# Score matmuls in four column strips, and scores alternating with values tile by tile

**Profile.** How to read it: one execution, slowest core, us unless ns; L and a number is a source line. 1 busy time by engine, 2 the same in 40 slices (tenths; PEclk the granted TensorE clock), 3 DMA queues, 4 the chain that set the end, 5 groups by cost and what they waited for, 6 DMA issues and landing times. The chain is left out here.

```text
span 11670.5 us, 371828 instructions
## 1 busy us (share of the span) xinstructions
PE 11323.6 (97%) x135154; PEld 4566.6 (39%) x135154; DVE 10517.9 (90%) x10586; ACT 10532.2 (90%) x7639; POOL 5865.1 (50%) x3135
## 2 busy tenths in 40 slices
PE   5799999999899999999989999999998999999998
PEld 3333333333333333333333333333333333333334
DVE  7799999999899999999989999999998999999997
ACT  5799999999899999999979999999998999999996
POOL 4355555555355555555535555555554555555553
PEclk9899999999999999999999999999999999999999
DMA  8211111111211111111121111111111111111112
GB/s 268 73 36 34 36 35 35 36 35 35 67 34 36 35 35 36 34 36 36 34 66 34 36 35 35 36 35 35 36 51 50 34 36 36 34 36 36 34 36 85
DMA packets 326818, 531.75 MB, mean 46 GB/s; under 512 B 40015, under 2 KB 282198, under 8 KB 319958
## 3 DMA queue, kind: packets, MB, share of 16 engines
q1 hardware_dynamic: 326750, 530.76, 13.8%
HBM read 437.70 MB, written 92.91 MB: 45 GB/s over the span
## 5 line engine op out<-in xcount | busy, mean ns | idle before, releaser
L749 DVE TENSOR_TENSOR arena<-scores,arena 128x834 f32<-128x834 f32 x10240 | 10052.3, 1022 | 929.6 <-PE scores L677 733.7
L829 POOL TENSOR_TENSOR arena<-arena 128x834 f32<-128x834 f32 x3072 | 5747.5, 1871 | 5532.4 <-ACT arena L806 5532.4
L800 ACT ACTIVATE arena<-arena 128x2502 f32<-128x2502 f32 (+1 forms) x3584 | 7780.3, 2185 | 0.0
L696 PE MATMUL acc<-arena,values 128*9 128x208 f32 (+1 forms) x106496 | 5961.4, 341 | 1.6 <-ACT arena L800 1.6
L677 PE MATMUL scores<-queries,keys 75*128 75x512 bf16 (+1 forms) x26624 | 5918.9, 343 | 6.1 <-ACT arena L762 5.5
L696 PEld LDWEIGHTS acc<-arena,values 128*9 128x9 f32 x106496 | 2281.2, 89 | 3165.1 <-issue 1592.3
L677 PEld LDWEIGHTS scores<-queries,keys 75*128 75x128 bf16 x26624 | 2019.7, 98 | 3508.6 <-issue 1449.1
L806 ACT ACTIVATE arena<-scores 128x834 f32<-128x834 f32 x3072 | 2663.9, 867 | 737.8 <-PE scores L677 737.3
L656 PE MATMUL scores<-ident,nat 128*128 128x128 f32 x384 | 59.9, 326 | 181.3 <-ACT arena L760 93.6
L233 POOL TENSOR_TENSOR arena<-nat,arena 128x1024 bf16<-128x1024 f32 x52 | 110.7, 2130 | 144.3 <-ACT arena L315 144.3
L789 ACT COPY attended_sb<-acc 105x209 f32<-105x209 f32 x512 | 168.0, 328 | 5.8 <-PE acc L696 5.8
(11 more groups left out here) (79 smaller groups left out, 748.8 us busy)
## 6 DMA issues: line engine op xcount, KB each, us to landing
keys<-qk_pieces SPq DMA_DIRECT2D x1536, 156.0 KB
queries<-qk_pieces SPq DMA_DIRECT2D x1536, 39.1 KB
values<-values SPq DMA_DIRECT2D x512, 117.0 KB, 4.9
qk_pieces<-arena SPq DMA_DIRECT2D x13, 3072.0 KB, 15.0
values<-arena SPq DMA_DIRECT2D x26, 1152.0 KB, 7.1
nat<-in_adj SPq DMA_DIRECT2D x16, 1663.5 KB, 17.1
attended<-attended_sb SPq DMA_DIRECT2D x1024, 7.3 KB
attended<-attended_sb SPq DMA_DIRECT2D x1024, 7.3 KB
```

The costliest lines, as they stand in the source:

```text
L696: last = nc.tensor.matmul(acc[32 * c:32 * c + VC, b, 0:w], values[b][:, t * VC:(t + 1) * VC], e[:, CHS[c]:CHS[c + 1]], start=(k == 0), sto ...
L749: nc.vector.tensor_tensor(xd[:, path.buffer(b, t), :], scores[:, path.slot(t), 0:W], bias[:, t, :], ALU.add).then_inc(biased, 1)
L800: nc.scalar.activation(e, e, ACT.Exp).then_inc(exped, 1)
L829: nc.gpsimd.tensor_tensor(e[:, :], e[:, :], bias[:, t, :], ALU.mult).then_inc(factored, 1)
```

**Starting point.**

- time, median of 3 runs (lowest to highest): 11680.18 us (11669.21 to 11687.5)
- span of the profiled execution: 11670.5 us
- TensorE matmul busy: 11323.6 us (97%), 135154 instructions
- TensorE weight loads busy: 4566.6 us (39%), 135154 instructions
- VectorE busy: 10517.9 us (90%)
- ScalarE busy: 10532.2 us (90%)
- GpSimd busy: 5865.1 us (50%)

**Computes.**

```python
h = jnp.maximum(_layernorm(x, axis=-1), 0.0)      # 3327 x 128
q = (h @ Wq.T).reshape(d, n, 8)                   # d = 128, n = 3327
k = (h @ Wk.T).reshape(d, n, 8)
v = (h @ Wv.T).reshape(d, n, 8)
a = jnp.einsum('dnh,dmh->dnm', q, k) * d ** (-0.5) + adj + adj
a = softmax(a, axis=2)
out = jnp.einsum('dnm,dmh->dnh', a, v).reshape(n, 8 * d)
x = x + out @ Wo.T
```

**Patch.** Each score matmul, which wrote all 128 keys of a tile for one segment of the queries, becomes four matmuls of 32 keys each, with the same queries streamed to each of four column strips; they write the same PSUM slot in four groups of 32 partitions. And TensorE's order becomes: the scores of one tile, nine steps ahead, then the values of one tile.

```diff
+QR = P // CH
...
                 for a, w in SEGS:
-                    last = nc.tensor.matmul(scores[:, path.slot(t), a:a + w], keys[b][:, t * P:(t + 1) * P],
-                                            queries[b][:, a:a + w], start=True, stop=True)
+                    for c in range(CH):
+                        last = nc.tensor.matmul(scores[QR * c:QR * (c + 1), path.slot(t), a:a + w],
+                                                keys[b][:, t * P + QR * c:t * P + QR * (c + 1)],
+                                                queries[b][:, a:a + w], start=True, stop=True,
+                                                tile_position=(0, QR * c))
                 last.then_inc(scored, 1)
...
             with pe.Fori(0, HALF - 1) as pair:
-                for s in range(0, len(steps), 2):
-
-                    for nxt in (s + AHEAD, s + AHEAD + 1):
-                        if nxt < len(steps):
-                            score(pair, *steps[nxt])
-                        else:
-                            score(pair + 1, *steps[nxt - len(steps)])
-                    for b, k in steps[s:s + 2]:
-                        weigh(pair, b, k)
-            for s in range(0, len(steps), 2):
-                for nxt in (s + AHEAD, s + AHEAD + 1):
+                for s, (b, k) in enumerate(steps):
+                    nxt = s + AHEAD
                     if nxt < len(steps):
-                        score(HALF - 1, *steps[nxt])
-                for b, k in steps[s:s + 2]:
-                    weigh(HALF - 1, b, k)
+                        score(pair, *steps[nxt])
+                    else:
+                        score(pair + 1, *steps[nxt - len(steps)])
+                    weigh(pair, b, k)
+            for s, (b, k) in enumerate(steps):
+                if s + AHEAD < len(steps):
+                    score(HALF - 1, *steps[s + AHEAD])
+                weigh(HALF - 1, b, k)
```

**Forecast.** TensorE bounds the attention before, ScalarE after: 20.0 us plus 0.3 us for hand-over gives 20.3 us a batch. (21.37 - 20.3) x 512 = 548 us less, so 11,130 us, range 10,950 to 11,500.

**After the run.** New time over old: 0.9215, so faster.

The changed kernel took 10,768.15 us (median; 10,765.48 to 10,769.97) beside 11,683.84 us for the kernel before in the same comparison: a ratio of 0.9215, 95% interval 0.9202 to 0.9228.

The account below looks back on a forecast made before the run.

Parts of the forecast that it names:

- The main cause, as forecast: In TensorE's attention rounds, about 0.125 us, twice a round, goes at full-width/strip block changes; strips for both make it nearly free.
- TensorE bounds the kernel before: In the attention before the change, TensorE sets the pace: 0.82 us a tile, 21.37 us a batch of 26 tiles.
- ScalarE becomes the limit: In the changed attention, ScalarE bounds at 20.0 us a batch, ahead of VectorE at 19.6 us; TensorE no longer bounds.
- the size of ScalarE's floor: ScalarE's time per attention batch without waits: it idled 1.39 us a batch, so it could go at 20.0 us.
- the hand-over through three slots: Allowance for ScalarE, VectorE and TensorE handing on through only three slots: 0.3 us more, giving 20.3 us a batch.
- The issue of more instructions does not limit: On TensorE in the attention, the doubled number of score instructions was not expected to set the pace.
- the prediction's case of 0.80 us a tile: If the doubled number of score instructions holds TensorE at some 0.80 us a tile, the kernel takes 11,400 us.
- The strongest way to a slower kernel: TensorE's 0.125 us belongs to bf16/fp32 passages, occurring twice as often: about 13,370 us; chance of slower by over 0.2%: 0.16.

**Why the prediction was right in its direction and wrong in its size.**

**The main cause, as forecast: TensorE lost 0.125 us at every change between a full-width block and a strip block, and with scores and values in strips of the same width it loses nearly nothing.** Blocks that started 0.82 us apart with 0.695 us of columns start 0.70 to 0.71 us apart with the same columns; a batch of 26 tiles fell from 21.37 to 19.60 us, and 512 batches make 906 of the 916 us. With the strips alone, in the old order of two tiles of scores and two of values, the kernel took 10,791.75 us, ratio 0.9244. That shows that it was not the passage between bf16 and fp32 work, which was still there as often, and not the finer alternation, which added some 25 to 35 us. Whether the time goes in emptying the array or in a weight load that is no longer made ahead, the runs leave open. With the scores in two strips of 64 keys and the values in strips of 32 the cost was all there, 0.13 us a passage, and the kernel took 11,781.88 us, ratio 1.0092: what counts is that both kinds of block divide the array alike.

The Trainium skill, page "TensorEngine Tiling (Array Packing)", section "Key Properties", says that changing the tiling mode, as against the tile, drains TensorE. The traces agree in so far as each change costs time and none is seen without one; the page gives no duration, and here one change measured 0.12 to 0.13 us, at 1.2 GHz as at 2.4 GHz. The page "TensorE: Matmul & The Clock Gate", section "Measured speedup vs the span model", states 2.38 times for three column strips with 512 columns each; here, in a steady stream, four strips of 32 keys gave a tile's scores in 0.35 us, the time of one strip's 834 columns (0.348 us), so the overlap of four was all but complete.

**TensorE bounds the kernel before: right.** With half of ScalarE's main exponentials left out, the kernel before took 11,675.87 us, ratio 0.9994. VectorE's work was not cut there, so that it was no limit stays argued from its idle time.

**ScalarE becomes the limit: right.** With the same exponentials left out, the changed kernel took 10,518.11 us in place of 10,768.15 us, and VectorE then ran without a break, at 19.12 us a batch.

**The step that failed: the size of ScalarE's floor.** The prediction took as ScalarE's floor the batch less its idle time, 21.37 - 1.39 = 20.0 us, added 0.3 us for the hand-over through three slots, and got 20.3 us a batch and 11,130 us. Measured were 19.60 us. By the rows of the changed kernel the floor is about 19.3 us, 0.7 us lower than predicted, and 512 times 0.7 us are some 360 us: the whole of the 362 us by which the forecast was off. The 0.3 us for the hand-over came true.

The floor was mis-sized because idle time in the profile does not hold all that a wait costs. ScalarE in the kernel before, an exponential of three tiles and the next instruction, which waits for scores:

```profile
5007.13 2.28 ACT L800 ACTIVATE arena<-arena 128x2502 f32<-128x2502 f32 x1
5009.64 0.87 ACT L806 ACTIVATE arena<-scores 128x834 f32<-128x834 f32 x1 [0.23 <-PE scores L677]
```

and in the changed kernel, where it does not wait:

```profile
5104.85 2.30 ACT L800 ACTIVATE arena<-arena 128x2502 f32<-128x2502 f32 x1
5107.03 0.88 ACT L806 ACTIVATE arena<-scores 128x834 f32<-128x834 f32 x1
```

From start to start it is 2.51 us with the wait and 2.18 us without. The wait cost 0.33 us, of which the profile called 0.23 us idle: an instruction that waits for nothing starts about 0.1 us before the end of the one ahead, and a wait takes that overlap away too. There were five such waits in a batch, and one more place where the next instruction started after 2.30 us with no idle time shown, so ScalarE's floor lay about 0.6 us below the predicted 20.0 us. VectorE shows the same: taken as the batch less its idle time it had a floor of 19.6 us, and without waits it went at 0.957 us an addition (with records of 1.02 us each), 19.1 us a batch.

The other term, 0.3 us for the coupling, had no row behind it, and that it fits is luck. In the changed kernel it is one round of waits in each batch, seen here on its three engines:

```profile
5107.96 0.54 PE L679 MATMUL scores<-queries,keys 75*32 75x512 bf16 x8 [0.21 <-ACT arena L806]
5108.64 3.83 DVE L749 TENSOR_TENSOR arena<-scores,arena 128x834 f32<-128x834 f32 x4 [0.18 <-PE scores L679]
5111.46 0.87 ACT L806 ACTIVATE arena<-scores 128x834 f32<-128x834 f32 x1
5112.50 2.29 ACT L800 ACTIVATE arena<-arena 128x2502 f32<-128x2502 f32 x1 [0.17 <-DVE arena L749]
```

TensorE's scores wait for a slot that ScalarE's exponential empties, VectorE waits for these scores, and at the end of the four additions shown, at 5112.47 us, ScalarE is waiting for VectorE. From ScalarE's start at 5111.46 us to the next it is 1.04 us, where it is 0.74 to 0.75 us without a wait: 0.3 us, once a batch, and 19.60 less 0.3 us gives the 19.3 us above. That this round is what links the three waits is read from the rows; no run takes it away alone. With VectorE's and ScalarE's work halved the kernel took 10,265.96 us, 18.61 us a batch, so TensorE was not what held the changed kernel at 19.60 us.

**The issue of more instructions does not limit: right as the likeliest case.** The prediction spoke of a doubled number of score instructions; it is fourfold, 8 to a tile in place of 2, and 215,026 matmul records in place of 135,154 in all. They ran at 0.71 us a tile, 16 matmuls with 16 weight loads; the prediction's case of 0.80 us a tile did not come.

**The strongest way to a slower kernel did not come, and its price was too low.** It was that the cost belongs to the passage between bf16 and fp32, stays and occurs twice as often: 0.95 us a tile and 13,370 us. The cost does not belong to the type. But where it did occur twice as often, with full-width scores in turn with values tile by tile, the passages cost 0.12 us each as assumed and the kernel took 22,344.76 us, since TensorE's granted clock then stayed at 1.2 GHz through the attention.

**What to carry to other kernels.**

Where two kinds of matmul follow each other in short blocks, compare the time from block to block with the columns in it, not the busy share; if one kind is in strips and the other not, give both strips of the same width before thinking of their order. When another engine will become the limit, take its floor from start-to-start distances where it does not wait, not from its idle time: waits hide the overlap between neighbours. Count how many changes of the array a new order makes, and look at the granted clock first: in the one kernel here that made twice as many, they cost the clock and not only themselves.

**What the runs showed of the hardware that was not expected.**

A TensorE that never paused by the busy column was left at the lower clock. With full-width score blocks and strip blocks in turn, each of 834 columns, the granted clock was 0.50 through all four parts of the attention, with TensorE counted as 100% busy and 0.12 us without columns at each passage. The core could be granted more in the same execution: between the first part and the second, with value blocks one after another and then transposes, the granted clock was 0.81 to 0.90 from 5790 to 5830 us and 0.93 from 5850 to 5860 us, and with the next part's blocks it was 0.50 again. With the passages once for 1,668 columns, as in the kernel before, blocks ran at the higher clock 4 to 11 us after the first value block of each of the four parts; with strips of 32 for both after 3 to 6 us; with the scores in strips of 64 after 5 to 20 us. Windows of the first part in the run with the alternation alone (the granted clock is the third number from the end):

```profile
395.00:400.00 5.00, 5.00 (x31) 0.78 (x30) 2.39 (x3) 3.16 (x3) 3.26 (x3) 0.50 0.00 0
400.00:410.00 10.00, 10.00 (x65) 1.68 (x68) 5.24 (x6) 4.67 (x3) 3.46 (x2) 0.50 0.01 2
```

and of the kernel before:

```profile
395.00:400.00 5.00, 5.00 (x40) 1.51 (x39) 3.34 (x4) 3.40 (x3) 3.94 (x3) 0.57 0.00 0
400.00:410.00 10.00, 10.00 (x122) 3.92 (x121) 8.88 (x10) 8.80 (x7) 5.29 (x4) 1.00 0.01 2
```

It is one run, and what about the passages keeps the clock down was not tried. The page "TensorE: Matmul & The Clock Gate" of the Trainium skill, section "Why this matters for your kernels", warns of idle gaps between bursts of matmuls as what lowers the clock; within a part here no such gap occurred, so the trace shows a clock that stays low in a case that this rule does not cover.

The cost of a passage between blocks that divide the array differently is nearly a fixed time: 0.12 us at 1.2 GHz and 0.125 us at 2.4 GHz, and 0.13 us with 64 columns of weights to a load in place of 128. A change of type alone, between strips of the same width, cost next to nothing: blocks of two tiles, 0.695 us of columns each, started 0.70 and 0.71 us apart.
